# Last stage of a graph network: scores from two rows per node spread by products with ones, aggregation in float32, elu's linear part added by VectorE from the banks

## The diff under test

Scores: before, each of the two terms of a score came from split products with the 256-deep transposed rows, broadcast to a whole bank: 12 products of 512 columns and 24 of 256 per group. After, one split product (6 of 512 columns) makes a bank of rows with the source and the target score of each node; ScalarE copies it, VectorE replaces the lower 64 partitions by the low part, and two products of 512 and four of 256 columns with a vector of ones at the right places spread the rows over the two score banks. The mask's products stay.

Aggregation: the transposed weights and the projected rows are kept in float32 (a copy each by ScalarE, no low parts), and eight float32 products of 256 columns replace 24 float32r products.

elu: elu(z) = z + max(-z, 0) + exp(-max(-z, 0)) - 1. VectorE adds z to the state straight from the banks (four operations), ScalarE makes max(-z, 0) from the banks (four operations) and one exponential; GpSimd adds the two parts as before. VectorE and ScalarE take the two banks in opposite order and change over by semaphores. The orders of work within the step change too.

```diff
-        pt_hi = sb("pt_hi", [P, GRAPHS, NB, N], F32R)
+        pt_hi, final_pt = sb_two("pt_hi", "final_pt", [P, GRAPHS, NB, N])
...
-        gt_hi = sb("gt_hi", [P, FB, TOK], F32R)
+        gt_hi, gt_f32 = sb_two("gt_hi", "gt_f32", [P, FB, TOK])
...
+        wh = [gt_f32[:, 2 * i:2 * i + 2, :].rearrange("p f (c d) -> p (f c) d", d=D)
+              for i in range(2)]
+        row_ps = t_ps[:, 0, :]
+        node_rows = w1_hi[:, 0, TOK:2 * TOK]
...
-            def project_hi(d, p):
+            def project_copy(d, p):
                 for b in range(2):
                     act.wait_ge(wh_done, 2 * d + b + 1)
-                    nc.scalar.activation(wh_hi[p][:, 2 * b:2 * b + 2, :],
+                    nc.scalar.activation(wh[p][:, 2 * b:2 * b + 2, :],
                                          y_ps[:, 2 * b:2 * b + 2, :], ACT.Copy
-                                         ).then_inc(wh_hi_done, 1)
-
-            def scale_result(d):
+                                         ).then_inc(wh_copied, 1)
+
+            def rows_hi(d):
+                act.wait_ge(rows_done, d + 1)
+                nc.scalar.activation(node_rows, row_ps, ACT.Copy).then_inc(row_hi_done, 1)
+
+            def negative_part(d):
 
                 act.wait_ge(agg_done, UNITS + d + 1)
-                act.wait_ge(inv_done, UNITS + d + 1)
+                act.wait_ge(neg_inv_done, d + 1)
                 if not (isinstance(d, int) and d == 0):
                     act.wait_ge(out_ready, d)
-                for c in range(TILES):
-                    ins = nc.scalar.activation(scaled[:, c, :], agg_ps[:, c, :], ACT.Identity,
-                                               scale=row_inv[:, c:c + 1])
-                ins.then_inc(agg_read, 1)
+                for b in (1, 0):
+                    if b == 0:
+                        act.wait_ge(result_half, GRAPHS * d + 1)
+                    for c in range(b * NB, (b + 1) * NB):
+                        ins = nc.scalar.activation(below_zero[:, c, :], agg_ps[:, c, :], ACT.Relu,
+                                                   scale=neg_inv[:, c:c + 1])
+                    ins.then_inc(neg_read, 1)
 
             def elu_exp(d):
 
-                act.wait_ge(agg_read, d + 1)
-                nc.scalar.activation(elu_neg, scaled, ACT.Relu, scale=-1.0).then_inc(neg_part, 1)
-                nc.scalar.activation(scaled, scaled, ACT.Relu)
-                act.wait_ge(neg_part, d + 1)
-                nc.scalar.activation(elu_neg, elu_neg, ACT.Exp, scale=-1.0).then_inc(elu_done, 1)
+                act.wait_ge(neg_read, GRAPHS * (d + 1))
+                nc.scalar.activation(elu_exp_part, below_zero, ACT.Exp, scale=-1.0
+                                     ).then_inc(elu_done, 1)
...
             def final_step(k, p):
+                first = isinstance(k, int) and k == 0
                 more, two_more, three_more = (not (isinstance(k, int) and k + n >= GROUPS)
                                               for n in (1, 2, 3))
+                if not first:
+                    negative_part(k - 1)
                 if more:
                     final_edges(k + 1, 1 - p)
-                transposed_hi(UNITS + k, pt_ps)
                 if two_more:
                     h_hi(k + 2, UNITS, fht_hi[p])
+                transposed_hi(UNITS + k, pt_ps, final_pt)
+                if not first:
+                    elu_exp(k - 1)
+                if more:
+                    project_copy(k + 1, 1 - p)
                 if three_more:
-                    final_norm(k + 3)
+                    final_norm(k + 3, 0, TILES // 2)
+                if two_more:
+                    rows_hi(k + 2)
                 if more:
-                    project_hi(k + 1, 1 - p)
                     act.wait_ge(inv_done, UNITS + k + 1)
                     exps(UNITS + k + 1, fprob[1 - p], weight, 1.0)
-                if more:
-                    scale_result(k)
-                    elu_exp(k)
+                if three_more:
+                    final_norm(k + 3, TILES // 2, TILES)
...
-            def source_part(c, p, last):
-                t_hi, t_lo = fht_hi[p], fht_lo[p]
-
-                own = slice(c * P, (c + 1) * P)
-                return split_product(s_ps[:, c, :],
-                                     [(t_hi[:, k, own], t_lo[:, k, own],
-                                       wa_hi[:, k:k + 1].to_broadcast([P, N]),
-                                       wa_lo[:, k:k + 1].to_broadcast([P, N]))
-                                      for k in range(KB)], first=False, last=last)
+            def node_score_rows(d, p):
+
+                pe.wait_ge(ht_split, KB * (UNITS + d + 1))
+                if isinstance(d, int) and d == 0:
+                    pe.wait_ge(wa_split, 1)
+                split_product(row_ps,
+                              [(wa_hi[:, k, :], wa_lo[:, k, :],
+                                fht_hi[p][:, k, :], fht_lo[p][:, k, :]) for k in range(KB)]
+                              ).then_inc(rows_done, 1)
 
             def final_scores(d, p):
 
 
                 pe.wait_ge(mask3_done, d + 1)
-                pe.wait_ge(ht_split, KB * (UNITS + d + 1))
                 if not (isinstance(d, int) and d == 0):
                     pe.wait_ge(leaky_done, d)
                 for b in range(GRAPHS):
@@ -1124,46 +1151,66 @@
                     nc.tensor.matmul(s_ps[:, tiles, :].rearrange("p c n -> p (c n)"), neg_diag[:, :],
                                      mask[:, p, tiles, :].rearrange("p c n -> p (c n)"),
                                      start=True, stop=False)
-                    hts = [part[:, :, b * N:(b + 1) * N] for part in (fht_hi[p], fht_lo[p])]
-                    split_product(s_ps[:, tiles, :],
-                                  [(wa_hi[:, KB + k:KB + k + 1].to_broadcast([P, P]),
-                                    wa_lo[:, KB + k:KB + k + 1].to_broadcast([P, P]),
-                                    *(part[:, k, :].unsqueeze(1).to_broadcast([P, NB, N])
-                                      for part in hts)) for k in range(KB)],
-                                  first=False, last=False)
-                for c in range(TILES):
-                    ins = source_part(c, p, c % NB == NB - 1)
+                pe.wait_ge(row_split, d + 1)
+                for b in range(GRAPHS):
+                    tiles = slice(b * NB, (b + 1) * NB)
+                    nc.tensor.matmul(s_ps[:, tiles, :], pick[:, 1:2].to_broadcast([P, P]),
+                                     node_rows[:, b * N:(b + 1) * N].unsqueeze(1).to_broadcast(
+                                         [P, NB, N]), start=False, stop=False)
+                    for c in range(b * NB, (b + 1) * NB):
+                        ins = nc.tensor.matmul(s_ps[:, c, :], node_rows[:, c * P:(c + 1) * P],
+                                               pick[:, 0:1].to_broadcast([P, N]),
+                                               start=False, stop=c % NB == NB - 1)
                 ins.then_inc(scores_done, 1)
...
+            def final_aggregate(d, p, halves=False):
+                pe.wait_ge(wh_copied, 2 * (d + 1))
+                for b in range(GRAPHS):
+                    pe.wait_ge(pt_hi_done, GRAPHS * (UNITS + d) + b + 1)
+                    for i in range(NB):
+                        for j in range(NB):
+                            ins = nc.tensor.matmul(agg_ps[:, b * NB + i, :],
+                                                   final_pt[:, b, j, i * P:(i + 1) * P],
+                                                   wh[p][:, b * NB + j, :],
+                                                   start=(j == 0), stop=(j == NB - 1))
+                    if halves and b == 0:
+                        ins.then_inc(agg_half, 1)
+                ins.then_inc(agg_done, 1)
+
             def final_step(k, p):
-                more = not (isinstance(k, int) and k == GROUPS - 1)
+                more, two_more = (not (isinstance(k, int) and k + n >= GROUPS) for n in (1, 2))
                 if more:
                     final_scores(k + 1, 1 - p)
-                if not (isinstance(k, int) and k == 0):
-                    pe.wait_ge(agg_read, k)
-                if not more:
+                else:
                     pe.wait_ge(leaky_done, k + 1)
                     keep_busy(3, s_ps)
+                if two_more:
+                    transpose_h((relu_done, GROUPS + k + 3))
+                if not (isinstance(k, int) and k == 0):
+                    pe.wait_ge(neg_read, GRAPHS * k)
+                    pe.wait_ge(result_half, GRAPHS * k)
                 transpose_prob(UNITS + k, (kept_done, k + 1), pt_ps, weight)
-                if not (isinstance(k, int) and k + 2 >= GROUPS):
-                    transpose_h((relu_done, GROUPS + k + 3))
                 if more:
                     project(k + 1, 1 - p)
                 else:
                     keep_busy(1, s_ps)
```

(173 more changed lines are left out.)

25 lines of the change are left out of this document (12 added, 13 removed).

## The program it belongs to

```python
def _L1_gnn_ref(h, adj, W, a):
    ALPHA, K_NUM, NEG_INF = 0.2, 16, -9000000000000000.0
    F_out = W.shape[1]
    Wh = jnp.einsum('bnf,fo->bno', h, W)
    e_src = Wh @ a[:F_out, 0]
    e_dst = Wh @ a[F_out:, 0]
    e = e_src[:, :, None] + e_dst[:, None, :]
    e = jnp.where(e > 0, e, ALPHA * e)
    e = jnp.where(adj > 0, e, NEG_INF)
    attention = jax.nn.softmax(e, axis=2)
    topk_vals = jax.lax.top_k(attention, K_NUM)[0]
    attention = jnp.where(attention < topk_vals[:, :, -1:], 0.0, attention)
    h_prime = jnp.einsum('bij,bjo->bio', attention, Wh)
    return jax.nn.elu(h_prime)
...
    h = jnp.maximum(_layernorm(x, axis=-1), 0.0)
    x = x + _L1_gnn_ref(h, adj, L1_gnn_W, L1_gnn_a)
```

## Where the time went without the edit

| | |
|---|---|
| time, median of 3 | 1601.46 us (1600.56 to 1603.18) |
| the profiled execution: time, span | 1601.41 us, 1599.6 us |
| busy over the span | TensorE 98%, VectorE 85%, ScalarE 77%, GpSimd 55% |
| the 78 us from 1422 to 1500 (last stage): busy | TensorE 78.00 us, VectorE 67.14 us, ScalarE 72.14 us, GpSimd 50.59 us |
| granted TensorE clock there | 1.00 |

### Profiler output for the unedited kernel

One profiled execution on the slowest core, in us unless ns is written; L12 is line 12 of the kernel. 1 busy time (PEld: TensorE's weight loads), 2 busy tenths in 40 slices (PEclk: granted clock), 3 DMA queues, 4 the chain that ended last, 5 costly groups with the idle time before them and its releaser, 6 DMA issues.

```text
span 1599.6 us, 35374 instructions
## 1 busy us (share of the span) xinstructions
PE 1573.0 (98%) x10778; PEld 1453.6 (91%) x10778; DVE 1354.3 (85%) x4013; ACT 1239.3 (77%) x2413; POOL 875.4 (55%) x724
## 2 busy tenths in 40 slices
PE   7999999999999999999999999999999999999997
PEld 5999999999998999999999989999999999999996
DVE  6799999999888787878787897888888887798886
ACT  4787888888877777777777777777777777689997
POOL 1364646555554545555454544666666666566553
PEclk8899999999999999999999999999999999999999
DMA  7201011020101000000000111000010101122221
GB/s 270 93 33 65 33 45 53 33 66 7 47 8 40 7 7 13 7 13 7 13 7 13 34 57 37 20 30 29 20 39 20 39 20 41 53 80 79 79 67 53
DMA packets 55059, 66.97 MB, mean 42 GB/s; under 512 B 2656, under 2 KB 47200, under 8 KB 54880
## 3 DMA queue, kind: packets, MB, share of 16 engines
q1 hardware_dynamic: 55008, 66.35, 12.9%
HBM read 53.76 MB, written 12.58 MB: 41 GB/s over the span
## 4 chain that ended last, share of the span: by engine, by line
PE 91%; DVE 4%; ACT 2%; issue 1%; DMA 1%; POOL 0%; SPq 0%; DVEq 0%; POOLq 0%; ACTq 0%
PE y_ps L932 12%; PE y_ps L934 12%; PE y_ps L933 12%; PE z_ps L932 11%; PE z_ps L933 11%; PE z_ps L934 11%; PE s_ps L934 4%; PE s_ps L932 4%; PE s_ps L933 4%; PE z_ps L981 3%; PE s_ps L955 3%; PE s_ps L944 1%; PE y_ps L1019 1%; PE z_ps L955 1%; DVE w_lo L1379 1%
## 5 line engine op out<-in xcount | busy, mean ns | idle before, releaser
L932 PE MATMUL y_ps<-w_hi,gt_hi 128*128 128x256 f32 x1536 | 438.3, 285 | 6.2 <-DVE w_lo L1379 6.2
L933 PE MATMUL y_ps<-w_lo,gt_hi 128*128 128x256 f32 x1536 | 434.3, 283 | 0.0
L934 PE MATMUL y_ps<-w_hi,gt_lo 128*128 128x256 f32 x1536 | 434.2, 283 | 0.0
L745 ACT ACTIVATE z_ps<-z_ps,b_col 128x512 f32<-128x512 f32 x384 | 254.3, 662 | 148.0 <-PE z_ps L934 132.7
L1349 DVE TENSOR_TENSOR gt_lo<-z_ps,gt_hi 128x512 fp32r<-128x512 f32 x384 | 262.7, 684 | 53.8 <-ACT gt_hi L748 51.8
L932 PE MATMUL z_ps<-ht_hi,w_hi 128*128 128x512 f32 x768 | 304.9, 397 | 0.4 <-DVE ht_lo L1343 0.3
L932 PEld LDWEIGHTS y_ps<-w_hi,gt_hi 128*128 128x128 f32 x1536 | 294.2, 192 | 8.6 <-DVE w_lo L1379 6.8
L933 PE MATMUL z_ps<-ht_lo,w_hi 128*128 128x512 f32 x768 | 300.6, 391 | 0.0
L934 PE MATMUL z_ps<-ht_hi,w_lo 128*128 128x512 f32 x768 | 299.6, 390 | 0.0
L531 POOL TENSOR_TENSOR h_bias<-h,vec 128x1024 f32 (+1 forms) x48 | 116.2, 2421 | 329.3 <-DVE neg_max L1306 276.9
L933 PEld LDWEIGHTS y_ps<-w_lo,gt_hi 128*128 128x128 f32 x1536 | 294.3, 192 | 1.9
(11 more groups left out here) (166 smaller groups left out, 3698.2 us busy)
## 6 DMA issues: line engine op xcount, KB each, us to landing
h_bias<-in_adj SPq DMA_DIRECT2D x18, 512.0 KB, 4.2
state<-in_x SPq DMA_DIRECT2D x16, 512.0 KB, 3.6
mask<-mask_store SPq DMA_DIRECT2D x32, 256.0 KB, 2.7
w_raw<-in_x SPq DMA_DIRECT2D x16, 512.0 KB, 3.4
out_x<-state SPq DMA_DIRECT2D x15, 512.0 KB, 3.2
w_raw<-in_adj SPq DMA_DIRECT2D x13, 512.0 KB, 4.6
w_raw<-in_w SPq DMA_DIRECT2D x10, 512.0 KB, 4.6
mask_store<-mask SPq DMA_DIRECT2D x16, 256.0 KB, 4.4
```

The costliest lines, as they stand in the source:

```text
L745: nc.scalar.activation(z_ps[:, f % RING, :], z_ps[:, f % RING, :], ACT.Gelu, bias=b1_col[:, bass.ds(l * FB + f, 1)]).then_inc(g_done, 1)
L932: nc.tensor.matmul(out_ap, l_hi, r_hi, start=(first and n == 0), stop=False)
L933: nc.tensor.matmul(out_ap, l_hi, r_lo, start=False, stop=False)
L934: ins = nc.tensor.matmul(out_ap, l_lo, r_hi, start=False, stop=(last and n == len(pairs) - 1))
```

## Expected

TensorE bounded the last stage at 13.41 us a step; VectorE would then set it at about 12.4 us. Savings of 15 us over 15 steps, some 2 us and about 0.5 us gave 1601.5 - 17.5 = 1584 us (1574 to 1594).

## On the chip

Change in run time: +0.32%.

| | before | after |
|---|---|---|
| time, median of 8 | 1601.62 us (1598.80 to 1607.36) | 1607.48 us (1603.49 to 1611.07) |
| ratio to before | | 1.0032, 95% interval 1.0017 to 1.0048 |
| the profiled execution: time, span | 1601.41, 1599.6 us | 1603.49, 1601.7 us |
| from the second group's logits to the last group's (VectorE, 14 steps) | 188.0 us | 194.6 us |
| 1422 to 1500 us: TensorE, VectorE, ScalarE, GpSimd busy | 78.00, 67.14, 72.14, 50.59 us | 63.10, 70.20, 60.54, 49.90 us |

The account below looks back on a forecast made before the run.

Parts of the forecast that it names:

- the price of the negated inverse: In VectorE's step: making the negated inverse adds 0.2 us.
- The forecast's sum for a step: VectorE sets the step: 11.3 us of work plus about 1 us of waiting, about 12.4 us, 1.0 us less than before.
- TensorE stops being the bound: In the last stage: TensorE's step falls from 13.41 us to near 10.9 us, and VectorE then sets the step.
- The scores: In TensorE's step: the new spreading of the score rows, with its masks, takes near 1.4 us.
- their rows: In TensorE's step: making the rows of scores takes another 1.4 us.
- the float32 aggregation: In TensorE's step: eight float32 products of 256 columns take roughly 3.4 to 3.8 us, against 2.88 us before.
- The four additions to the state: In VectorE's step: four additions from the banks cost 1.6 us, as for the four keep operations.
- the wait for ScalarE's relu of the scores: In VectorE's step: about 1 us of waiting while ScalarE finishes the negative part and one relu of a score bank.
- The forecast's way to a slower kernel: VectorE's waits at result-bank hand-overs and row copies: some 2.5 us, step 13.8 us, 1606 us; chance of slower 0.06.
- a gain of 17.5 us: Whole kernel: 15 us over 15 steps, some 2 us from the first scores, about 0.5 us from the last step.
- the first scores: On TensorE's path before the steps: the cheaper first scores give some 2 us.
- the end: In the last step: its aggregation no longer waits for a low part, giving about 0.5 us.

## Looking back

### Why the prediction was wrong

**The cause of the outcome.** The change took TensorE off the limit and put VectorE on it, and it gave VectorE a new instruction of four columns (the negated inverse) that runs into GpSimd's addition of elu's part to the state. VectorE then waits until the addition ends: the instruction takes 1.4 to 1.6 us in the steady steps in place of 0.17 us, and in four early steps the negated maximum, a like instruction, takes 0.8 to 1.3 us instead. With GpSimd's additions cut from 256 to 8 columns, VectorE's program untouched, 14 steps took 181.8 us in place of 194.6 us and the kernel 1593.21 us in place of 1607.48 us; the steady step fell by 1.35 us, the held instruction by 1.40 us. With the additions whole and the two negations moved to ScalarE it took 1596.73 us. So the hold costs about 11 to 14 us (the differences of the medians; the 14 steps alone give 9.0 and 12.8 us), more than the 6 us by which the kernel became slower. Without it the change is a gain: ratios 0.9942 (0.9924 to 0.9961) and 0.9957 (0.9936 to 0.9978).

**How the hold looks in the trace.** In one steady step GpSimd's addition ran from 1468.86 to 1471.27 us; the negated inverse started at 1469.70 us and ended at 1471.29 us. The Trainium skill, page "SBUF — State Buffer", section "Who interferes with whom", says that VectorE and GpSimd share one pair of ports, that `tensor_scalar` can take it in a two-port mode, that a VectorE instruction with two SBUF inputs contends with GpSimd's reads, and that the later comer blocks while the earlier instruction runs. For the additions the trace agrees.

**The step that failed: the price of the negated inverse.** The forecast gave it 0.2 us and no row for it; 0.17 us is what such a small instruction takes when nothing holds it. It took 1.51 us from start to start on the engine that sets the step. The forecast's sum for a step was 12.4 us; measured were 13.88 us, and 12.52 us once the additions were short. Warnings stood in the trace before. The normalisation of the last group, four larger instructions of the same operation, took 3.44 us, one of them 2.47 us against a median of 0.41 us, while an addition ran from 1401.36 to 1403.80 us. The negated maximum had a median of 171 ns and a maximum of 737 ns; its three long ones (0.68 to 0.74 us) came just after GpSimd's mask operation had begun. VectorE's row and GpSimd's for each of the two, from the kernel before:

```profile
1400.52 3.44 DVE L1198 TENSOR_SCALAR state<-state,mean_var,rstd 128x256 f32<-128x256 f32 x4
1448.43 0.74 DVE L1554 TENSOR_SCALAR neg_max<-top_lists 128x4 f32<-128x4 f32 x1
```

```profile
1401.36 2.44 POOL L630 TENSOR_TENSOR state<-state,vec 128x1024 f32<-128x1024 f32 x1 [7.56 <-ACT vec L849]
1448.11 2.76 POOL L625 TENSOR_SCALAR mask<-h_bias 128x1024 bf16<-128x1024 int32 x1
```

**TensorE stops being the bound: right.** The forecast had its step at 10.9 us, below VectorE's. Its busy time in 78 us fell from 78.00 to 63.10 us. The scores took 1.12 us (forecast 1.4), their rows 1.49 us (1.4), the float32 aggregation 3.66 us (3.4 to 3.8). A granted clock below 1.00 after its longer waits (0.94 and 0.96 in two windows) doesn't explain the time: with TensorE kept busy in the wait the clock was 1.00 there and the kernel took 1607.71 us.

**VectorE's other terms: near enough.** The four additions to the state took 1.66 us (forecast 1.6), the rows' low part 0.69 us (0.6), the wait for ScalarE's relu of the scores 1.04 us (about 1). Without the hold they add up to 12.52 us, 0.1 us over the forecast.

**The forecast's way to a slower kernel was another one.** It named the hand-overs between VectorE and ScalarE at the result banks and the copy of the rows, with 2.5 us of waiting in a step of 13.8 us and 1606 us in all. That came near the measured step and time by luck: VectorE was idle 1.04 us in a steady step, in the kernel at 1593.21 us as well as in the one at 1607.48 us.

**Too large a gain, too.** Even with the additions cut short the kernel was at 1593.21 us, 9.4 us below the kernel before in the runs beside it (1602.58 us), and the forecast was a gain of 17.5 us. The forecast took 1.0 us from each of 15 steps alike. The steady step gained 0.89 us (13.41 to 12.52 us), but three of the 14 steps took 14.3 to 14.5 us: one has the normalisation of the last group on VectorE (2.09 us; the same step took 14.50 us in the kernel before), one the statistics and their combination (1.40 and 0.38 us), one waited 1.96 us for ScalarE's copy of the rows. In the kernel before, the step with the statistics took 13.55 us, since VectorE's idle time, 1.55 us in the step ahead, took most of them in. So the 14 steps gave 188.0 - 181.8 = 6.2 us. The stretch from the last mask load to the second group's logits gained 1.2 us (90.9 us before, 89.7 us after; the forecast had 2 us for the first scores), and the end almost nothing (22.25 us from the last logits to the end of the span before, 22.15 us with the short additions; the forecast had 0.5 us).

**What stays open.** GpSimd's mask operation holds the negations too, but not over its whole length, and why isn't settled. In the kernel before, three negated maxima came 0.32 to 0.37 us after a mask of 2.77 us had begun and ended 1.05 to 1.06 us after its start. Those negations that came 0.94 us or more after the start of a mask took 0.17 to 0.20 us. The mask has one SBUF input where the additions have two, and it writes bfloat16 from int32; these weren't varied one by one. With the negations on ScalarE seven of the keep operations' rows took 2.3 to 2.9 us where 1.67 us is usual, 6.6 us in all. That is more than the 3.5 us by which this kernel is above the one with short additions, but it wasn't taken away by itself.

### What to carry to other kernels

When a change makes VectorE the limit, lay each VectorE instruction that works from SBUF to SBUF, however small, against GpSimd's timeline: one of 0.17 us took up to 2.34 us where a GpSimd addition was under way. The hold counts as busy time, so look for it in a row's maximum beside its median. Taking the small work to ScalarE gave 11 us here; shifting GpSimd's order gave 0.27 us of a step of 13.87 us, as the hold then fell on both small instructions. And when the limiting engine changes, work that was hidden in the new one's idle time must be counted again.

### What the runs showed of the hardware

- A VectorE TENSOR_SCALAR of 128x4, SBUF to SBUF, that comes during a GpSimd TENSOR_TENSOR ends 20 to 40 ns after it (1471.29 against 1471.27 us; 1417.43 against 1417.40 us; 1496.97 against 1496.93 us). Five columns were held as four were (1.58 us).
- During the same kind of addition a RECIPROCAL of 128x4 took 0.17 us (1469.50 us), and MATCH_REPLACE8 and MAX8 their usual 0.41 us.
- GpSimd's mask operation held the negations only at its start. One that came 0.32 us after it took 0.74 us (1448.43 us, the mask from 1448.11 us and 2.76 us long); one that came 1.48 us after it took 0.17 us (1440.23 us, the mask from 1438.75 us and 2.77 us long). The page "SBUF — State Buffer" of the Trainium skill, section "Who interferes with whom", gives the pair of ports to the first comer for its whole instruction; for the mask it did not come out so, and the measurement decides.
- A SCALAR_TENSOR_TENSOR with two SBUF inputs took longer during the addition as well: 1.68 us at most, against a median of 0.48 us, with the negations on ScalarE.
- Eight float32 products of 256 columns took 3.66 us, or 0.46 us each, where three float32r products of the same size took 0.36 us (24 in 2.88 us).
